# Three PSUM banks instead of two for the V and the K/Q projections of a fused attention and FFN layer

### What does this kernel compute?

```python
def attn(x):                       # x: (2, 8192, 1024), 16 heads of 64
    xn = layernorm(x) * ln_gamma + ln_beta
    q, k, v = (split_heads(xn @ W.T + b) for W, b in ((Wq, bq), (Wk, bk), (Wv, bv)))
    s = q @ k.T / 8
    p = sigmoid(s - mu) * exp(s)
    return merge_heads((p / p.sum(-1)) @ v) @ Wo.T + bo
x = layernorm(x + attn(x))
x = layernorm(x + ffn(x))          # token-shift mix, three 1024x1024 matmuls
```

### What was edited?

The V projection rotates over three PSUM banks, and K and Q together over another three, in place of two and two. The small tensor `q1_ps` is released before these are allocated, so that eight banks hold them all with the two of the transposes. The SBUF buffers `v_ev` and `kt_ev` stay at two each.

```diff
-                pj_ps = [EP(nc.psum_tensor(f"pjp{i}", [128, 512], F32)) for i in range(2)]
-                kt_ps = [EP(nc.psum_tensor(f"ktp{i}", [128, 512], F32)) for i in range(2)]
-                q1_ps = EP(nc.psum_tensor("q1p", [128, 8], F32))
+                q1_scope = ExitStack()
+                q1_ps = q1_scope.enter_context(nc.psum_tensor("q1p", [128, 8], F32))
...
+                q1_scope.close()
+                pj_ps = [EP(nc.psum_tensor(f"pjp{i}", [128, 512], F32)) for i in range(3)]
+                kt_ps = [EP(nc.psum_tensor(f"ktp{i}", [128, 512], F32)) for i in range(3)]
...
+                ktq_ctr = [0]
...
                         for hf in range(2):
-                            if hf in last_pj_evac:
-                                tn.wait_ge(dv.sem, last_pj_evac[hf])
+                            bk = (2 * t + hf) % 3
+                            if bk in last_pj_evac:
+                                tn.wait_ge(dv.sem, last_pj_evac[bk])
...
                 def emit_ktproj(hh):
-                    cb = 0
                     for d2 in range(NB):
+                        bk = ktq_ctr[0] % 3
+                        ktq_ctr[0] += 1
...
-                            if (d2 % 2) in last_kt_bank:
-                                tn.wait_ge(dv.sem, last_kt_bank[d2 % 2])
+                            if bk in last_kt_bank:
+                                tn.wait_ge(dv.sem, last_kt_bank[bk])
...
                             if (hh, d2 - 2) in gK:
                                 v.wait_ge(dKs[d2 % 2].sem, gK[hh, d2 - 2])
...
-                            ins = v.tensor_copy(kt_ev[d2 % 2][:], kt_ps[d2 % 2][:])
+                            ins = v.tensor_copy(kt_ev[d2 % 2][:], kt_ps[bk][:])
                             dv.inc(ins)
                             vKE[hh, d2] = dv.v
-                            last_kt_bank[d2 % 2] = dv.v
+                            last_kt_bank[bk] = dv.v
```

More of the change, by code:

```diff
@@ L466, in _ @@
                         for hf in range(2):
-                            if hf in last_pj_evac:
-                                tn.wait_ge(dv.sem, last_pj_evac[hf])
+                            bk = (2 * t + hf) % 3
+                            if bk in last_pj_evac:
+                                tn.wait_ge(dv.sem, last_pj_evac[bk])
                             for c2 in range(NB):
-                                tn.matmul(pj_ps[hf][:],
+                                tn.matmul(pj_ps[bk][:],
                                           xnt_g[:, c2, 128 * (t % 4):128 * (t % 4 + 1)],
@@ L473, in _ @@
                                           start=(c2 == 0), stop=False)
-                            mm = tn.matmul(pj_ps[hf][:], ones_r[0:1, 0:128],
+                            mm = tn.matmul(pj_ps[bk][:], ones_r[0:1, 0:128],
                                            bve[0:1, 512 * hf:512 * (hf + 1)],
@@ L488, in _ @@
                                 "p a (h x) -> p a h x", h=2)[:, :, :, 0:64]
-                            src = pj_ps[hf][:].rearrange("p (a h x) -> p a h x",
+                            src = pj_ps[bk][:].rearrange("p (a h x) -> p a h x",
                                                          a=4, h=2)
@@ L492, in _ @@
                             dv.inc(ins)
-                            last_pj_evac[hf] = dv.v
+                            last_pj_evac[bk] = dv.v
                             v.wait_ge(dv.sem, dv.v)
@@ L508, in emit_ktproj, with _ @@
                 def emit_ktproj(hh):
-                    cb = 0
                     for d2 in range(NB):
+                        bk = ktq_ctr[0] % 3
+                        ktq_ctr[0] += 1
                         @blk.tensor
-                        def _(tn, hh=hh, d2=d2):
+                        def _(tn, hh=hh, d2=d2, bk=bk):
                             tn.wait_ge(dv.sem, vE[4 * hh + 3])
-                            if (d2 % 2) in last_kt_bank:
-                                tn.wait_ge(dv.sem, last_kt_bank[d2 % 2])
+                            if bk in last_kt_bank:
+                                tn.wait_ge(dv.sem, last_kt_bank[bk])
                             for c2 in range(NB):
-                                tn.matmul(kt_ps[d2 % 2][:],
+                                tn.matmul(kt_ps[bk][:],
                                           wk_sb[:, c2, 128 * d2:128 * (d2 + 1)],
@@ L520, in _ @@
                                           start=(c2 == 0), stop=False)
-                            mm = tn.matmul(kt_ps[d2 % 2][:],
+                            mm = tn.matmul(kt_ps[bk][:],
                                            bke[0:1, 128 * d2:128 * (d2 + 1)],
@@ L527, in _ @@
                         @blk.vector
-                        def _(v, hh=hh, d2=d2):
+                        def _(v, hh=hh, d2=d2, bk=bk):
                             v.wait_ge(pe.sem, pK[hh, d2])
@@ L553, in emit_qproj, with _ @@
                     for d2 in range(NB):
+                        bk = ktq_ctr[0] % 3
+                        ktq_ctr[0] += 1
                         @blk.tensor
-                        def _(tn, hh=hh, d2=d2, qw=qw):
+                        def _(tn, hh=hh, d2=d2, qw=qw, bk=bk):
                             tn.wait_ge(dv.sem, vE[4 * hh + 3])
-                            if (d2 % 2) in last_kt_bank:
-                                tn.wait_ge(dv.sem, last_kt_bank[d2 % 2])
+                            if bk in last_kt_bank:
+                                tn.wait_ge(dv.sem, last_kt_bank[bk])
                             for c2 in range(NB):
-                                tn.matmul(kt_ps[d2 % 2][:, 0:qw],
+                                tn.matmul(kt_ps[bk][:, 0:qw],
                                           wq_sb[:, c2, 128 * d2:128 * (d2 + 1)],
@@ L563, in _ @@
                                           start=(c2 == 0), stop=False)
-                            mm = tn.matmul(kt_ps[d2 % 2][:, 0:qw],
+                            mm = tn.matmul(kt_ps[bk][:, 0:qw],
                                            bqe[0:1, 128 * d2:128 * (d2 + 1)],
@@ L570, in _ @@
                         @blk.vector
-                        def _(v, hh=hh, d2=d2, lq=lq, qw=qw):
+                        def _(v, hh=hh, d2=d2, lq=lq, qw=qw, bk=bk):
                             v.wait_ge(pe.sem, pQ[hh, d2])
                             ins = v.tensor_copy(qt_sb[:, d2, lq:lq + qw],
-                                                kt_ps[d2 % 2][:, 0:qw])
+                                                kt_ps[bk][:, 0:qw])
                             dv.inc(ins)
                             vQE[hh, d2] = dv.v
-                            last_kt_bank[d2 % 2] = dv.v
+                            last_kt_bank[bk] = dv.v
                             v.wait_ge(dv.sem, dv.v)
```

### What did one profiled run look like?

The page is one execution under the profiler, slowest core; times in us unless marked ns, Lnnn a source line. Parts: engine busy times, 40 slices in busy tenths (PEclk is TensorE's granted clock), DMA queues, the critical chain, the costliest instruction groups (busy, mean ns, idle before and its releaser), DMA issues.

```text
span 6826.5 us, 68699 instructions; the slowest of 8 cores (6812.6 to 6826.5 us)
## 1 busy us (share of the span) xinstructions
PE 4769.7 (70%) x15252; PEld 1269.9 (19%) x15252; DVE 3565.4 (52%) x3913; ACT 4596.4 (67%) x5573; POOL 833.8 (12%) x1568
## 2 busy tenths in 40 slices
PE   3487777767777776777777677777767777775544
PEld 0132232551111111111111111111111111111212
DVE  2233333336666665666666566666656666664342
ACT  0111111669999994999999499999949998992111
POOL 1233343220000000000000000000000000000111
PEclk7688888555555556555555655555565555556666
DMA  5312221331111011111111111111111110111211
GB/s 154 117 57 71 76 78 64 114 113 32 32 32 31 31 32 40 32 32 32 31 31 32 40 32 32 32 31 31 32 40 32 32 32 29 32 32 40 66 58 62
DMA packets 182632, 332.78 MB, mean 49 GB/s; under 512 B 37354, under 2 KB 119274, under 8 KB 182260
## 3 DMA queue, kind: packets, MB, share of 16 engines
q0 software_dynamic: 77696, 199.85, 9.2%
q1 hardware_dynamic: 104564, 128.54, 6.5%
HBM read 277.39 MB, written 50.86 MB: 48 GB/s over the span
## 4 chain that ended last, share of the span: by engine, by line
ACT 46%; PE 19%; DVE 14%; issue 12%; DMA 4%; POOL 3%; DVEq 1%; ACTq 0%; POOLq 0%; SPq 0%
ACT tbf L708 34%; ACT ebf L711 11%; DVE wbf L825 6%; PE pr_ps L1180 3%; POOL vd L502 3%; PE o_ps L809 2%; PE ktp L517 2%; PE st_ps L777 2%; DVE dinvb L842 1%; PE pjp L470 1%; PE pp L982 1%; PE o_ps L813 1%; DMA ktd<-ktev 1%; PE trp L435 1%; PE ktp L560 1%
## 5 line engine op out<-in xcount | busy, mean ns | idle before, releaser
L825 DVE SCALAR_TENSOR_TENSOR wbf<-tbf,ebf 128x1024 bf16<-128x1024 bf16 (+1 forms) x2560 | 2591.3, 1013 | 1814.7 <-ACT ebf L711 1741.8
L708 ACT ACTIVATE tbf<-st_ps,mubc 128x1024 bf16<-128x1024 f32 (+1 forms) x2560 | 2950.0, 1152 | 350.9 <-PE st_ps L781 217.2
L711 ACT ACTIVATE ebf<-st_ps,ln2b 128x1024 bf16<-128x1024 f32 (+1 forms) x2560 | 2957.8, 1155 | 0.0
L809 PE MATMUL o_ps<-wbf,vbx 128*65 128x512 bf16 (+1 forms) x2560 | 1325.6, 518 | 1139.5 <-DVE wbf L825 1106.7
L813 PE MATMUL o_ps<-wbf,vbx 128*65 128x512 bf16 (+1 forms) x2560 | 1374.9, 537 | 0.0
L777 PE MATMUL st_ps<-qt_sb,ktb 64*128 64x512 bf16 (+1 forms) x2560 | 1298.8, 510 | 88.9 <-ACT ebf L711 75.9
L781 PE MATMUL st_ps<-qt_sb,ktb 64*128 64x512 bf16 (+1 forms) x2560 | 1316.4, 517 | 0.0
L741 POOL DMA_DIRECT2D ktb<-ktd x640 | 343.2, 536 | 4330.4 <-PE st_ps L781 4253.8
L809 PEld LDWEIGHTS o_ps<-wbf,vbx 128*65 128x65 bf16 x2560 | 334.7, 131 | 2208.9 <-issue 2180.2
L777 PEld LDWEIGHTS st_ps<-qt_sb,ktb 64*128 64x128 bf16 x2560 | 253.2, 100 | 1710.9 <-issue 1686.1
L625 ACT ACTIVATE stv<-stv,epsA 128x4 f32<-128x4 f32 x16 | 4.8, 297 | 636.9 <-DVE stv L639 636.9
(11 more groups left out here) (186 smaller groups left out, 2557.6 us busy)
## 6 DMA issues: line engine op xcount, KB each, us to landing
vbx<-vd SPq DMA_DIRECT2D x640, 132.0 KB, 2.1
ktb<-ktd POOLq DMA_DIRECT2D x640, 128.0 KB, 2.3
xg<-xkv SPq DMA_DIRECT2D x64, 512.0 KB, 3.6
vd<-vev POOLq DMA_DIRECT2D x512, 33.0 KB, 2.9
ktd<-ktev POOLq DMA_DIRECT2D x128, 128.0 KB, 2.0
woh_sb<-wos POOLq DMA_DIRECT2D x80, 128.0 KB, 2.6
xq<-xkv SPq DMA_DIRECT2D x16, 512.0 KB, 5.7
wch<-wrs POOLq DMA_DIRECT2D x32, 256.0 KB, 3.1
```

What stands on the lines that cost most here:

```text
L708: ac.inc(s.activation(tbuf[k % WBUF][:].rearrange("p (h w) -> p h w", h=2)[:, :, 0:W], srcv, AF.Tanh, bias=mubc[:], scale=0.5))
L711: a2.inc(s.activation(ebuf[k % WBUF][:].rearrange("p (h w) -> p h w", h=2)[:, :, 0:W], srcv, AF.Exp, bias=ln2b[:], scale=1.0))
L809: tn.matmul(o_ps[par][0][0:65, 0:W], vb[c2 % 4][:, 132 * j:132 * j + 65], wbuf[k2 % WBUF][:, 0:W], start=(k2 == 0), stop=(k2 == KS - 1))
L825: s1.inc(v.scalar_tensor_tensor(vw(wbuf[k % WBUF][:]), vw(tbuf[k % WBUF][:]), 1.0, vw(ebuf[k % WBUF][:]), op0=AX.add, op1=AX.mult))
```

### What were the times without the change?

| what | value |
| --- | --- |
| time, median of 2 | 6831.26 us |
| profiled execution, its time | 6828.06 us |
| profiled execution, span of the slowest core | 6826.5 us |
| spans of the 8 cores | 6812.6 to 6826.5 us |
| busy PE / DVE / ACT / POOL | 4769.7 / 3565.4 / 4596.4 / 833.8 us |
| last K matmul of the projection stage starts | 1204.8 us |
| first K matmul of the projection stage starts | 283.2 us |

### Did it help?

The kernel now needs 0.69% less time.

The changed kernel took 6765.61 us (median of 11 runs, 6758.87 to 6803.09) against 6815.34 us (median of 10, 6807.63 to 6848.17). The ratio is 0.9931, 95% interval 0.9912 to 0.9951: 49.7 us or 0.7% faster. The profiled execution has a span of 6756.0 us, 70.5 us less than the one of before; it took 6757.57 us, less than any timed run of its kernel, and the profiled execution of before (6828.06 us) is slower than the median of its own, so the timed difference is the one to go by.

A forecast was written before the change was run, and what follows sets the result against it. TensorE was taken to pace the projection stage, some 920 us, losing its K banks once per group; attention and FFN untouched. 6831 - 40 = 6791 us, range 6755 to 6825 us.

The forecast's parts named there:

- the V bank is worth next to nothing: Projection stage: V matmuls waited only 2.1 us for a bank against 50.4 for K, so the gain must come from K.
- the cause of the lost bank: K blocks of a group: VectorE's third K copy waits until 1027.50 for the first K store, issued behind the V stores.
- The cost of one wait: TensorE around the fifth K block: 3.07 us idle plus 1.66 us of slower matmuls, 4.7 us in all.
- 2 to 4 us per group: K projection: gain per group, over 16 groups 30 to 60 us, taken as 40 us.
- the 1 us that stays: With a third bank TensorE does the fifth K block during the stall; only the sixth waits, about 1 us.
- The discount for groups with a short stall: Projection groups: the 30 to 60 us gain is less where the stall is short; 40 us taken.
- the path: End of a group: last K copy some 3 us earlier, so VectorE starts the next group earlier and the gain counts.
- The strongest way to be slower: Projection stage: bunched K stores land after 4.8 us, holding VectorE 2 to 3 us longer per group; about 6875 us, held unlikely.

### Why was the prediction right?

The prediction was 6791 us, 40 us below the 6831 us then known, with a range of 6755 to 6825. The measured time is 6765.61 us, and 49.7 us below the kernel before, whose median with more runs is 6815.34 us. Of the 25 us between forecast and time 16 are that base, the rest is a gain taken 10 us too small. The range was drawn wide for the 34 us between the two runs then known, and the time lies in its lower quarter.

**Main cause.** The gain comes from the third K and Q bank. It lets TensorE do one more K block while VectorE's copies wait for a K store: the K matmuls waited 37.7 us per core for a bank before and 9.9 us after. With that bank alone the kernel took 6809.77 us against 6865.05 us on the same chip (ratio 0.9917, 0.9888 to 0.9945), where the whole change gave 0.9930 (0.9903 to 0.9957). On another chip the K bank alone gave 0.9951 (0.9934 to 0.9968) and the third V bank alone 0.9995 (0.9970 to 1.0021). The prediction said that the V bank is worth next to nothing since the V matmuls waited only 2.1 us: right.

**What holds VectorE.** The prediction put the cause of the lost bank at the K store, issued behind the V stores, for which the third K copy waits because there are two SBUF buffers. Giving K four SBUF buffers and leaving the two PSUM banks cut the wait of the K matmuls for a bank to 0.6 to 12.3 us per core and the time by 1.5% (6770.2 against 6870.3 us, ratio 0.9849). With both remedies the ratio was 0.9871 (0.9825 to 0.9916), no better. These two ran on different chips, but adding up would have given about 0.98. So the bank is only what passes the wait for the store on to TensorE, and the third bank hides part of it; the four buffers remove it where VectorE waits. That the store is late because it stands behind the V stores is read from the rows and was not tested: in one group before, its copy ended at 1019.68, GpSimd was issuing V stores until about 1022.6, and the K store went out at 1022.58. No run issued it in another order. The Trainium skill, "DMA: Bandwidth & Descriptors", section "Anatomy of one DMA", gives a transfer issued by GpSimd a fixed part of about 2.0 us, most of it the confirmation that the last byte has landed. With the data time that the section adds, bytes / 436e9, a K store of 128 KB would take about 2.3 us, an estimate from that page. The K stores here have a median of 2.0 us from issue to landing, a little less. The first one of a group, right behind the V stores, took 4.9 us in one group before (1022.58 to 1027.50) and in one after (979.73 to 984.63).

**The cost of one wait.** The prediction priced it at 3.07 us of idleness and 1.66 us of matmuls at a slower pace after it. Both parts were there and both shrank: in one group after, the wait was 1.14 us and the block behind it took 1.89 us, where it was 3.56 us. Part of the mean over all cores is not the change: in the profiled execution of before, cores 0, 1, 6 and 7 ran their late groups at a clock of 0.81 (last section). On cores 2 to 5, which did not, the wait went from 45.4 to 10.1 us on average and the mean K matmul from 404 to 381 ns. K blocks that took over 3 us were 71 of 1024 before and 2 after. On the slowest cores the K matmuls' busy time fell from 268.3 to 244.6 us. The granted clock of the kernel before, in the stretches ahead of the wait of 3.07 us and behind it, shows it (us, busy PE, PEld, DVE, ACT, POOL, clock, DMA share, GB/s):

```profile
1020.00:1025.00 5.00, 5.00 (x23) 1.77 (x20) 0.69 (x1) 0.00 (x0) 3.66 (x7) 1.00 0.38 72
1028.00:1032.00 4.00, 3.66 (x9) 1.11 (x9) 0.89 (x2) 0.00 (x0) 1.08 (x2) 0.57 0.16 66
```

and of the kernel after, round the wait of 1.14 us:

```profile
974.00:982.00 8.00, 8.00 (x35) 2.92 (x33) 2.10 (x4) 0.00 (x0) 6.24 (x12) 1.00 0.26 64
982.00:990.00 8.00, 6.86 (x30) 2.50 (x30) 2.77 (x4) 0.00 (x0) 1.62 (x3) 1.00 0.13 49
```

The clock was 1.00 (2.4 GHz) ahead of the long wait and 0.57 behind it, that is mostly at the lower level (1.2 GHz), and it stayed at 1.00 through the short wait. The Trainium skill, "TensorE: Matmul & The Clock Gate", section "What's actually happening", states two levels of 1.2 and 2.4 GHz set by recent activity; these rows agree. The share of the clock in the gain was not separated. Filling part of the wait with 160 needless matmuls on the kernel before gave 18 us (ratio 0.9967, 0.9956 to 0.9979), but waits stayed behind the fill (one of 3.12 us, with a block of 3.57 us after it), and the traces don't show where the 18 us were won.

**The size of the gain.** The prediction gave 2 to 4 us per group and took 40 us over 16 groups, which is 2.5 us each. Its own rows gave more: a stall of 4.7 us less the 1 us that stays is 3.7 us, and so it came: from VectorE's third K copy to the first instruction of the next group it was 12.2 us in one group before and 8.5 us in one after, 3.7 us less. The discount for groups with a short stall was too large. On cores 2 to 5 the time from group to group fell from 72.4 to 69.0 us in the groups with Q and from 55.0 to 51.6 us in the others, 3.4 us on average, inside the 2 to 4. Over the 15 steps that is 51 us, and 49.7 us were timed. So the stall's cost, the 1 us that stays and the path were right, and the average over the groups was sized too small.

The spans of the two profiled executions differ by more, 70.5 us, and the rows say why. The last K matmul of the slowest core started 55.0 us earlier (1204.8 and 1149.8 us). The other 15.5 us lie behind the projection stage, which the change doesn't touch: in the execution of before, cores 2 to 5 ran the FFN partly at a granted clock of 0.81 and took 632 to 640 us behind the last exponential of the attention, where cores 0, 1, 6 and 7, and all cores after the change, took 618 to 621 us. Core 3, the slowest, in the FFN (us, busy PE, clock, DMA share, GB/s):

```profile
6323.00:6342.00 19.00, 13.40 (x51) 0.81 0.28 92
```

**The strongest way to be slower.** It was that the K stores would bunch and each land after 4.8 us. They did not: the K store's median landing was 2.0 us before and after, and the prediction's reason, two SBUF buffers allow only two stores under way, stands. VectorE's K copies did wait longer for K stores on the slowest cores, 147.4 us in 75 waits against 93.5 us in 20:

```profile
DVE ktev L534 <- DMA ktd<-ktev: 93.5, 20, 7.6
```

```profile
DVE ktev L541 <- DMA ktd<-ktev: 147.4, 75, 6.6
```

Little of it reached the end of a group: the last K copy started 0.59 us after the last K matmul on average, 0.42 us more than before.

### What carries over to other kernels?

When TensorE waits for a PSUM bank, look at what the copy that frees the bank waits for. If that is a store, more SBUF buffers for the store's source remove the wait, while one more PSUM bank only covers one block of it, and the two don't add. On one chip two more buffers (four instead of two) gave 1.5%, where the third K bank alone gave 0.5%; on another the change gave 0.7%, and with the buffers besides 1.3%. Look at the floor, too: with both remedies no K matmul waits and a group takes 51.2 us. On the first chip the bank alone already brought it to 51.6 us. Four buffers were not run there; from the time between the first and the last K matmul (860.8 us after the change, 852.3 us with both remedies on another chip) the estimate is 8.5 us more. Compare such changes on one chip: the same changed kernel waited 9.9 us per core for K banks on one chip and 45.2 us on another.

### What was not expected of the hardware?

- A granted clock of 0.81 in long busy stretches. In the kernel before, cores 0 and 1 show it in the projection stage from 701 us on and cores 6 and 7 from 900 us on, and cores 2 and 3 do not at the same time; cores 2 to 5 show it in the FFN. Core 0, then core 3 (us, busy PE, clock, DMA share, GB/s):

```profile
948.00:976.00 28.00, 28.00 (x100) 0.81 0.20 48
```

```profile
948.00:968.00 20.00, 19.82 (x83) 1.00 0.36 60
```

  On core 7 a block of eight K matmuls took 2.27 us in such a stretch instead of 1.90, and several groups had no bank wait at all, since TensorE was slow enough for the copies. On these four cores the last K matmul started 14 us later than on the other four (1215.4 and 1201.5 us on average). In the profiled execution after, no core shows it. Three runs on the other chips do: three K banks alone both times, and the change again. Wherever it held for long, it came on two neighbouring cores together (0 and 1, 2 and 3, 4 and 5, 6 and 7). The Trainium skill, "TensorE: Matmul & The Clock Gate", section "Seeing it yourself", states a clock of 13/16 (0.8125) for a whole die once three of its cores run dense matmuls. The level agrees; that the whole die takes it does not.
- The K wait of one and the same kernel after was 9.9 us per core on one chip and 45.2 us on another, and the kernel before took 6815.34, 6870.30 and 6865.05 us on the three. The ratio of the change was the same on both chips where it ran, 0.9931 and 0.9930. What makes the chips differ stays open.
